# Another table of places for five interleaved stages of a token pipeline on one core

## The chip, the cores and the metric

The kernel runs on one core of one Trainium2 chip. The core has TensorE (matmuls), VectorE, ScalarE and GpSimd, each with its own in-order queue of instructions, and SyncE, whose queue issues all the DMAs here. The metric is the device time of one execution in microseconds (us); lower is better.

## What is computed

The input x is 32 images of 96 channels and 56x56 pixels. Layer 0 is a convolution block (1x1 to 576 planes, depthwise 3x3, 1x1 back to 96, each with ternary weights and a batch norm, then the sum with x). Layer 1, with which this document deals, works on the 3136 pixels of an image as tokens:

```
t = tokens(x)                                  # 3136 tokens x 96 channels
h = relu(bn(layernorm(t) @ w1.T))              # 192 channels
X = fft(h over tokens)
xr = relu(X.real * rd - X.imag * idg + rb);  xi = relu(X.imag * rd + X.real * idg + ib)
t = t + bn(ifft(xr + 1j * xi).real @ w2.T)
t = t + ffn(layernorm(t))                      # 96 -> 384 -> relu -> 96, quantised
```

## The kernel before

A first part computes batch statistics and the convolution block and ends about 2564 us into the execution. The change does not touch it. The second part, `tokens_stage`, is a software pipeline over the 32 images. It has `NB + LAGS - 1 = 36` turns. In turn `tau` each engine's program walks the steps `s` from 0 to 1999 (`NT = 2000`) and at each one emits the items whose entry in the dictionary `PLACES` is `s + 2000 * lag`, for image `tau - lag`. A place between 4000 and 5999 thus belongs to the image that came in two turns earlier. The places set nothing but the order of the instructions in each engine's queue: an instruction starts when those ahead of it on its engine are done and its semaphores have arrived. Items are written here with their index in the list, as `w1 0` for the first entry of `w1`.

The items of one image, in the order of its data:

- `load_in`, `act_bn3`, `pool_y` (7 chunks of 448 tokens): load, scale (ScalarE, L1562) and add (GpSimd, L1606) the tokens into `y`; `store_t` saves them.
- First layer norm, in two halves (`0` has four chunks, `1` three): `mean1` (TensorE, L1291) and `square1` (L1296) put the means of the tokens and of their squares into the PSUM banks `L0` and `L1`; `act_mean1` squares the mean (L1530), `dve_var1` forms the variance (VectorE, L1661) and clips it (L1663), `act_std1` takes the root (L1497), and `row1` copies the result by four (or three) DMAs into the 97th partition of `y` (L1208). `mean1 1` waits until `dve_var1 0` has read the banks.
- `w1` (14 items, TensorE, L1412) multiplies `y` with the weights and gives the standard deviation in an extra column. `w1 0` waits for the DMAs of `row1 0`, `w1 8` for those of `row1 1`. Then `dve_rstd1` (L1688), `act_h` (relu and scale, L1556), `stage1` (L1421), `act_a` (L1549) and `store_a`, in two-item steps. The next `w1` waits for `act_h` (one bank).
- `load_b`, then six `spectrum` items (L1367, L1364), which wait for it; `act_scaled`, `dve_real`, `pool_imag`, `act_relu`, `dve_fold` (L1657).
- `w2`, `dve_wz` (L1736), `stage3` (L1382), `dve_c` (L1744), eight times in one bank, each waiting for the one before; `store_c`, `load_d`.
- `stage4` (7, TensorE, L1392) and `dve_residual` (L1712), by turns; the second layer norm (`mean2`, `square2`, `act_mean2`, `dve_var2`, `act_std2`, `dve_rstd2`, `spread_mean`, `spread_rstd`, `dve_centre`, `dve_norm`).
- `mlp1` (21, TensorE, L1348) into two banks by turns, so that each waits for the copy `act_h16` (L1487) of the one two earlier; `dve_bias1` (L1669), `dve_relu1` (7, L1676), which `mlp2` (7, L1403) waits for; `act_o`, `dve_bias2`, `pool_out`, `store_out`. `load_t` of the next image waits for `pool_out`.

TensorE's queue of a middle turn around the first layer norm, from `spectrum 0` on, is: `spectrum 0`, `stage3 6`, `spread_rstd 3`, `w2 7`, `mlp1 18`, `stage3 7`, `mlp1 19`, `mlp2 5`, `mlp1 20`, `spectrum 1`, `mean1 0`, `square1 0`, `mlp2 6`, `mean1 1`, `square1 1`, `spectrum 2`, `stage4 0`, `w1 0`, `stage4 1`, `w1 1`, `w2 0`.

Of the kernel before, what the change touches and what calls it, by code (L numbers as in the profile page):

```python
# [98 lines left out]
def build(nc, x4, cw1, g1, b1, cw2, g2, b2, cw3, g3, b3, aw1, bn1g, bn1b, bn1m, bn1v, ar, ai, arb, aib,  # L99
# [13 lines left out]
    with keep:  # L113
# [909 lines left out]
        with st:  # L1023
# [3 lines left out]

NT = 2000
LAGS = 5
PLACES = {'load_in': (0, 5, 11, 13, 31, 260, 387),  # L1030
 'act_bn3': (0, 42, 113, 215, 625, 753, 862),
 'pool_y': (117, 138, 236, 263, 315, 872, 920),
 'store_t': (784,),
 'act_square1': (1194, 1813),
 'mean1': (1711, 1749),
 'square1': (1712, 1775),
 'act_mean1': (1755, 1818),
 'dve_var1': (1712, 1848),
 'act_std1': (1814, 2175),
 'row1': (1940, 2121),  # L1040
 'w1': (1830, 1876, 1971, 1986, 2153, 2228, 2366, 2404, 2471, 2538, 2683, 2812, 2935, 3041),
 'dve_rstd1': (1845, 1916, 2020, 2091, 2258, 2326, 2355, 2380, 2523, 2668, 2701, 2834, 2989, 3049),
 'act_h': (1855, 1991, 2023, 2081, 2159, 2317, 2408, 2577, 2656, 2803, 2826, 2898, 2964, 3105),
 'stage1': (1964, 1983, 2094, 2202, 2347, 2371, 2453, 2483, 2703, 2826, 2889, 3009, 3114, 3129),
 'act_a': (2006, 2043, 2109, 2188, 2343, 2526, 2638, 2742, 2851, 2879, 2934, 3018, 3117, 3158),
 'store_a': (2068, 2199, 2282, 2591, 2702, 3054, 3085),
 'load_b': (3343, 3361, 3379, 4116),
 'spectrum': (3436, 3658, 3780, 4224, 4433, 4801),
 'act_scaled': (3527, 3739, 3984, 4317, 4626, 4873),
 'dve_real': (3532, 3730, 4006, 4345, 4696, 5015),  # L1050
# [36 lines left out]

def tokens_stage(nc, st, NB, x, out, z3_d, t_d, a_d, c_d, t1_d, t4_d, g2_d, g3_d, mean_w, s3, w1a, w2p, w2q, w2shift,
# [721 lines left out]
```

## Time and profile before

| | before |
|---|---|
| median of 3 runs | 5309.86 us (5309.28 to 5315.02) |
| the profiled execution | 5309.28 us |
| its span, first to last instruction | 5307.5 us |
| tokens stage within it | about 2564 to 5307.5 us |
| TensorE busy over the span | 94% |
| mean granted TensorE clock | 0.96 |

The profile is of one execution. Its page gives busy times by engine, the chain of work that ended last and the costliest groups of instructions; the trace behind it answers questions on one stretch, one line or one wait. The granted clock is 1.00 when TensorE runs at 2.4 GHz and 0.50 when it runs at 1.2 GHz.

### The profile page before, as it was taken

The page shows a single profiled execution, that of the slowest core. Times are in us where ns is not written, and L with a number is a line of the kernel's source. Part 1 is how long each engine was busy: PE and PEld are TensorE (multiplying, and loading weights), DVE is VectorE, ACT ScalarE, POOL GpSimd, SP SyncE. Part 2 cuts the span into 40 slices and gives each one's busy share as a digit, 9 for nine tenths or more (in the row PEclk, how much of TensorE's full clock was granted, in tenths as well). Part 3 has the DMA queues.
Part 4 walks back from the last instruction along what each step waited for, and adds up shares of the span by engine and source line. Part 5 has one row for each costly group of instructions (what it writes and reads, how often), then busy time and mean ns, then how long its engine had stood idle before and what let it go on. Part 6 is the DMA issues. An engine that isn't in the chain of part 4 may idle for free.

```text
span 5307.5 us, 146982 instructions
## 1 busy us (share of the span) xinstructions
PE 4996.8 (94%) x59604; PEld 3331.4 (63%) x59604; DVE 3699.8 (70%) x6406; ACT 3513.3 (66%) x5895; POOL 2520.6 (47%) x1508
## 2 busy tenths in 40 slices
PE   8989999999999989999589999999999999999997
PEld 8955555555555544444366677776776766776763
DVE  1166776776778757777257877877877778778775
ACT  4455665665666578888367777777776777777762
POOL 0067777777777756666223333333333333333321
PEclk9989999999999999999799999999999999999996
DMA  7656776777777699999456656656666566566541
GB/s 162 161 149 178 190 188 177 191 191 182 184 192 184 166 361 418 416 416 417 155 153 179 176 168 180 179 168 176 181 173 175 173 183 176 175 177 176 168 138 48
DMA packets 500652, 1061.12 MB, mean 200 GB/s; under 512 B 178048, under 2 KB 346976, under 8 KB 466976
## 3 DMA queue, kind: packets, MB, share of 16 engines
q1 hardware_dynamic: 499984, 1051.72, 66.5%
q8 instruction: 479, 7.85, 0.6%
q14 instruction: 189, 1.55, 0.1%
HBM read 552.39 MB, written 478.94 MB: 194 GB/s over the span
## 4 chain that ended last, share of the span: by engine, by line
PE 40%; DVE 6%; issue 3%; DMA 1%; ACT 1%; SPq 0%; DVEq 0%; POOL 0%; POOLq 0%; ACTq 0%
PE bank_w L1412 6%; PE bank_s L1421 5%; PE bank_x L1367 5%; PE bank_l L1321 4%; PE bank_o L1392 3%; PE bank_c L1375 3%; PE bank_c L1376 3%; PE bank_c L1382 2%; PE bank_l L1348 2%; PE bank_o L1403 2%; DVE h L1669 1%; DVE zp L1657 1%; PE bank_l L1309 1%; PE bank_x L1364 1%; PE bank_l L1315 1%
## 5 line engine op out<-in xcount | busy, mean ns | idle before, releaser
L762 POOL TENSOR_TENSOR hlo<-h,hhi 128x1682 f16<-128x1682 f32 x288 | 977.6, 3394 | 375.5 <-DVE hhi L815 375.5
L775 DVE BATCH_NORM_STATS2 stats<-z 128x6 f32<-128x392 f32 x1152 | 597.1, 560 | 434.2 <-ACT z L715 424.1
L725 ACT ACTIVATE h<-c1ps,s 128x1568 f32<-128x1568 f32 x288 | 479.3, 1664 | 627.5 <-PE c1ps L641 627.5
L673 PE MATMUL dwps<-hhi,taps 64*64 64x392 f16 x13824 | 691.7, 331 | 7.5 <-issue 7.4
L673 PE MATMUL dwps<-hlo,taps 64*64 64x392 f16 x13824 | 684.3, 328 | 5.7 <-issue 5.7
L1613 POOL TENSOR_TENSOR s_plus<-d_minus,imag_scaled 128x448 f32<-128x448 f32 (+1 forms) x192 | 210.8, 1098 | 810.1 <-ACT imag_scaled L1472 807.0
L920 ACT ACTIVATE z2m<-z2m,s 128x784 f32<-128x784 f32 x512 | 489.7, 1029 | 103.0 <-DMA z2m<-z_scratch 102.2
L1622 POOL TENSOR_TENSOR onat<-tb,o 96x448 f32<-96x448 f32 x224 | 235.8, 1053 | 669.0 <-DVE o L1682 669.0
L673 PEld LDWEIGHTS dwps<-hhi,taps 64*64 64x64 f16 x13824 | 381.0, 106 | 248.3 <-issue 102.1
L944 POOL TENSOR_TENSOR h_split<-z2m,h_split 128x1568 f16<-128x1568 f32 x128 | 405.3, 3166 | 264.6 <-DVE h_split L983 264.6
L673 PEld LDWEIGHTS dwps<-hlo,taps 64*64 64x64 f16 x13824 | 405.6, 106 | 187.3 <-issue 9.5
L1556 ACT ACTIVATE h<-bank_w,rt 112x192 f32<-112x192 f32 x896 | 329.0, 423 | 209.4 <-DVE rt L1688 202.4
L1487 ACT ACTIVATE h<-bank_l 128x448 f16<-128x448 f32 x672 | 342.1, 547 | 151.5 <-PE bank_l L1348 147.6
L1606 POOL TENSOR_TENSOR y<-zin,x_tok 96x448 f32<-96x448 f32 x224 | 254.8, 1149 | 377.1 <-ACT zin L1562 371.5
L1412 PE MATMUL bank_w<-w1a,y 97*112 97x193 f32 x1792 | 388.1, 340 | 15.0 <-ACT h L1556 9.5
L1421 PE MATMUL bank_s<-h,t1c 112*128 112x192 f32 x1792 | 386.5, 338 | 3.4 <-ACT a L1549 3.1
L956 PE MATMUL pps<-z2m,w3T 128*96 128x392 f32 x1024 | 361.0, 495 | 15.3 <-ACT z2m L920 15.3
L193 POOL TENSOR_TENSOR xlo<-xin,x_packed 96x448 f16<-96x448 f32 x224 | 233.8, 1045 | 284.4 <-ACT x_packed L184 284.3
L1421 PEld LDWEIGHTS bank_s<-h,t1c 112*128 112x128 f32 x1792 | 295.7, 192 | 87.7 <-issue 48.3
L1375 PE MATMUL bank_c<-w2p,zp 128*112 128x96 f32 x1856 | 342.1, 266 | 2.3 <-DVE cc L1744 2.2
L1376 PE MATMUL bank_c<-w2q,zq 128*112 128x96 f32 x1856 | 339.1, 265 | 0.0
L1412 PEld LDWEIGHTS bank_w<-w1a,y 97*112 97x112 f32 x1792 | 293.5, 182 | 71.3 <-ACT h L1556 29.4
(226 smaller groups left out, 10684.5 us busy)
## 6 DMA issues: line engine op xcount, KB each, us to landing
z_scratch<-z SPq DMA_DIRECT2D x1152, 196.0 KB, 3.3
z2m<-z_scratch SPq DMA_DIRECT2D x64, 1960.0 KB, 15.9
z2m<-z_scratch SPq DMA_DIRECT2D x64, 1568.0 KB, 11.5
a_scratch<-a SPq DMA_DIRECT2D x224, 384.0 KB, 3.4
bt<-a_scratch SPq DMA_DIRECT2D x96, 672.0 KB, 7.5
c_scratch<-cc SPq DMA_DIRECT2D x128, 336.0 KB, 4.2
d<-c_scratch SPq DMA_DIRECT2D x128, 336.0 KB, 4.2
xa<-in_x_dram SPq DMA_DIRECT2D x32, 1176.0 KB, 7.5
```

The costliest lines, as they stand in the source:

```text
L673: ins = nc.tensor.matmul(dw[64 * j:64 * j + 64, r, g, 0:QN], taps[half, u, da, dx, :, :].rearrange("p y c -> p (y c)"), part[half, s, a0:a ...
L725: nc.scalar.activation(to, src, ACT.Relu, bias=s1[:, 1, u:u + 1], scale=s1[:, 0, u:u + 1]).then_inc(h_ready, 1)
L762: nc.gpsimd.tensor_tensor(to, h, hi, ALU.subtract).then_inc(lo_ready, 1)
L775: nc.vector.bn_stats(stats[:, i, v, at:at + 6], z2[:, v % 3, g, r, :]).then_inc(s_stat, 1)
L920: nc.scalar.activation(v, v, ACT.Relu, bias=s2[:, 1, t:t + 1], scale=s2[:, 0, t:t + 1]).then_inc(h2_ready, 1)
L944: nc.gpsimd.tensor_tensor(lo, h32, hi, ALU.subtract).then_inc(lo_ready, 1)
L956: nc.tensor.matmul(banks[m], w3T[:, t, :], z2m[:, c // 2, 4 * m + t, cols], start=(t == 0), stop=False)
L1375: nc.tensor.matmul(o, zp[:, k1 // 8 % 2, k1 % 8, :], w2p[:, :], start=True, stop=False)
L1376: ins = nc.tensor.matmul(o, zq[:, k1 // 2 % 8, :], w2q[:, e * C:e * C + C], start=False, stop=True)
L1412: ins = nc.tensor.matmul(WB[0:TP, 0, e * (H + 1):(e + 1) * (H + 1)], y[:, par, 2 * g + e, :, :].rearrange("p a b -> p (a b)"), w1a[:, :], ...
L1421: ins = nc.tensor.matmul(SB[:, 0, e * H:e * H + H], t1c[:, 2 * g + e, :], h[:, g % 2, e * H:e * H + H], start=True, stop=True)
L1487: nc.scalar.activation(h16[:, c % 2, q, :], LL[k % 2][:, 0, 0:CH], ACT.Copy).then_inc(h16_done, 1)
```

## The change

Only the numbers in `PLACES` change. No instruction is added, removed or resized, no wait is edited, and each item keeps its engine. The diff, cut to the lists that matter below:

```diff
- 'act_bn3': (0, 42, 113, 215, 625, 753, 862),
- 'pool_y': (117, 138, 236, 263, 315, 872, 920),
- 'mean1': (1711, 1749),
- 'square1': (1712, 1775),
- 'act_mean1': (1755, 1818),
- 'dve_var1': (1712, 1848),
- 'act_std1': (1814, 2175),
- 'row1': (1940, 2121),
- 'w1': (1830, 1876, 1971, 1986, 2153, 2228, 2366, 2404, 2471, 2538, 2683, 2812, 2935, 3041),
- 'act_h': (1855, 1991, 2023, 2081, 2159, 2317, 2408, 2577, 2656, 2803, 2826, 2898, 2964, 3105),
- 'load_b': (3343, 3361, 3379, 4116),
- 'spectrum': (3436, 3658, 3780, 4224, 4433, 4801),
- 'dve_fold': (3679, 3759, 4264, 4677, 4800, 5110),
- 'w2': (3942, 4347, 4470, 4584, 5108, 5225, 5358, 5469),
- 'dve_wz': (4100, 4331, 4510, 4724, 5128, 5218, 5372, 5503),
- 'stage3': (4119, 4403, 4521, 4819, 5164, 5272, 5438, 5514),
- 'dve_c': (4185, 4414, 4609, 4899, 5161, 5275, 5460, 5542),
- 'load_t': (4965, 5127, 5461, 5539, 5823, 5927, 6024),
- 'stage4': (5819, 5871, 5975, 6081, 6143, 6193, 6204),
- 'dve_residual': (5831, 5969, 6058, 6161, 6182, 6300, 6321),
- 'mlp1': (6551, 6573, 6591, 6605, 6723, 6791, 6919, 6926, 6980, 7009, 7069, 7090, 7242, 7244, 7269, 7273, 7342, 7351,
-          7496, 7530, 7628),
- 'act_h16': (6764, 6805, 6806, 6816, 6827, 6839, 6946, 6956, 6972, 7001, 7062, 7094, 7210, 7213, 7243, 7289, 7399,
-             7410, 7610, 7619, 7691),
- 'dve_relu1': (6748, 6969, 7080, 7244, 7326, 7446, 7667),
- 'mlp2': (6834, 6971, 7215, 7326, 7407, 7596, 7739),
- 'act_o': (6901, 7026, 7199, 7478, 7523, 7630, 7816),
- 'store_out': (8159,)}
...
+ 'act_bn3': (341, 496, 576, 750, 888, 1052, 1183),
+ 'pool_y': (362, 517, 597, 771, 909, 1074, 1204),
+ 'mean1': (2073, 2154),
+ 'square1': (2092, 2169),
+ 'act_mean1': (2117, 2210),
+ 'dve_var1': (2135, 2289),
+ 'act_std1': (2171, 2329),
+ 'row1': (2189, 2347),
+ 'w1': (2289, 2391, 2443, 2495, 2569, 2775, 2860, 2933, 3060, 3116, 3234, 3309, 3398, 3460),
+ 'act_h': (2356, 2422, 2474, 2533, 2650, 2830, 2915, 3040, 3098, 3161, 3290, 3367, 3438, 3521),
+ 'load_b': (3765, 3781, 3901, 4264),
+ 'spectrum': (3897, 4032, 4326, 4731, 5023, 5149),
+ 'dve_fold': (4058, 4242, 4649, 5041, 5247, 5516),
+ 'w2': (4511, 4821, 4966, 5189, 5507, 5690, 5795, 5969),
+ 'dve_wz': (4557, 4867, 5029, 5235, 5571, 5736, 5841, 5990),
+ 'stage3': (4678, 4894, 5097, 5289, 5594, 5754, 5864, 6007),
+ 'dve_c': (4722, 4918, 5156, 5334, 5672, 5778, 5928, 6039),
+ 'load_t': (5469, 5531, 5706, 5743, 5963, 6068, 6230),
+ 'stage4': (6371, 6424, 6476, 6551, 6602, 6659, 6712),
+ 'dve_residual': (6397, 6449, 6501, 6576, 6627, 6684, 6737),
+ 'mlp1': (7177, 7183, 7228, 7250, 7260, 7283, 7431, 7437, 7493, 7501, 7546, 7569, 7729, 7735, 7771, 7777, 7834, 7840,
+          7995, 8001, 8026),
+ 'act_h16': (7198, 7210, 7244, 7263, 7275, 7303, 7461, 7484, 7510, 7543, 7559, 7586, 7742, 7754, 7783, 7794, 7847,
+             7857, 8008, 8020, 8052),
+ 'dve_relu1': (7300, 7373, 7549, 7616, 7820, 7887, 8100),
+ 'mlp2': (7361, 7443, 7576, 7647, 7847, 7941, 8127),
+ 'act_o': (7389, 7473, 7601, 7671, 7871, 7981, 8159),
+ 'store_out': (8253,)}
```

The order that results on TensorE, from `spectrum 0` on: `spectrum 0`, `mlp2 5`, `spread_rstd 3`, `w2 7`, `mlp1 18`, `mlp1 19`, `stage3 7`, `mlp1 20`, `spectrum 1`, `mean1 0`, `square1 0`, `mlp2 6`, `mean1 1`, `square1 1`, `w1 0`, `spectrum 2`, `stage4 0`, `w1 1`, `stage1 0`, `stage4 1`. The first layer norm of an image moves from the end of its own turn to the start of the next one, `spectrum 0` with it.

On VectorE the order after `dve_real 0` becomes `dve_bias2 5`, `dve_bias1 18`, `dve_c 7`, `dve_bias1 19`, `dve_fold 0`, `dve_bias1 20`, `dve_relu1 6`, `dve_var1 0`, `dve_real 1`, `dve_bias2 6`, `dve_fold 1`, `dve_var1 1`; before, `dve_fold 0` stood behind `dve_relu1 6`, and `dve_var1 0` right behind it. On ScalarE `act_std1 0` now stands behind `act_o 6`, where it stood ahead of it.

## Rows read from the trace of the kernel before

**Rows 1.** The page, part 1: busy time of each engine

```profile
PE 4996.8 (94%) x59604; PEld 3331.4 (63%) x59604; DVE 3699.8 (70%) x6406; ACT 3513.3 (66%) x5895; POOL 2520.6 (47%) x1508
```

**Rows 2.** Windows: stretch, us, busy of PE, PEld, DVE, ACT, POOL, PEclk, DMA

```profile
2804.90:2886.00 81.10, 77.99 (x546) 56.69 (x544) 63.22 (x121) 59.20 (x116) 28.25 (x27) 0.96 0.61 174
4260.20:4338.40 78.20, 75.00 (x547) 54.94 (x544) 62.34 (x120) 59.15 (x115) 28.43 (x27) 1.00 0.63 181
2726.00:5062.80 2336.80, 2240.14 (x15778) 1652.51 (x15781) 1831.37 (x3476) 1717.16 (x3334) 817.83 (x753) 0.97 0.61 175
```

**Rows 3.** Waits of 3500 to 4960 us (18 turns): total us, times, longest

```profile
PE bank_l L1291 <- DVE va L1661: 30.8, 18, 1.8
...
PE bank_l L1348 <- DVE yq L1702: 10.0, 36, 0.4
PE bank_l L1348 <- ACT h L1487: 9.6, 18, 0.5
```

**Rows 4.** Timeline of one middle turn around the first layer norm

```profile
3531.92 0.94 PE L1296 MATMUL bank_l<-sq,mean_w 96*32 96x448 f32 x8
3532.73 2.09 DVE L1657 SCALAR_TENSOR_TENSOR zp<-d_minus,s_plus 128x448 f32<-128x448 f32 x2
...
3534.74 0.61 DVE L1661 TENSOR_TENSOR va<-bank_l,m2a 128x448 f32<-128x448 f32 x1
...
3535.41 1.02 PE L1291 MATMUL bank_l<-y,mean_w 96*32 96x448 f32 x6 [1.76 <-DVE va L1661]
...
3536.86 2.41 SPq L1208 DMA_DIRECT2D y<-va  x4
3537.86 3.76 PE L1367 MATMUL bank_x<-g2c,bt 112*128 112x112 f32 x16
...
3542.90 0.87 PE L1412 MATMUL bank_w<-w1a,y 97*112 97x193 f32 x4
```

**Rows 5.** Windows between `square1 0` and `w1 0`, in two turns

```profile
4261.96:4265.46 3.50, 2.40 (x15) 0.63 (x16) 3.46 (x7) 3.19 (x6) 2.84 (x2) 1.00 0.59 156
4265.46:4268.98 3.52, 2.78 (x24) 2.59 (x24) 1.95 (x4) 1.15 (x2) 0.00 (x0) 1.00 0.46 104
3532.86:3542.90 10.04, 8.23 (x40) 5.81 (x40) 5.83 (x9) 4.37 (x7) 2.61 (x2) 0.66 0.56 142
```

**Rows 6.** Timeline of a turn whose `w1 0` waited for its row

```profile
4261.02 0.94 PE L1296 MATMUL bank_l<-sq,mean_w 96*32 96x448 f32 x8
...
4262.81 0.61 DVE L1661 TENSOR_TENSOR va<-bank_l,m2a 128x448 f32<-128x448 f32 x1
...
4268.98 0.91 PE L1412 MATMUL bank_w<-w1a,y 97*112 97x193 f32 x4 [0.75 <-DMA y<-va]
```

**Rows 7.** The same three steps in the first turn, with one image alone

```profile
2593.08 1.72 PE L1296 MATMUL bank_l<-sq,mean_w 96*32 96x448 f32 x8
...
2595.45 0.63 DVE L1661 TENSOR_TENSOR va<-bank_l,m2a 128x448 f32<-128x448 f32 x1 [30.77 <-ACT m2a L1530]
...
2600.94 1.63 PE L1412 MATMUL bank_w<-w1a,y 97*112 97x193 f32 x4 [1.60 <-DMA y<-va]
```

**Rows 8.** TensorE's timeline behind two pauses in the drain

```profile
5145.79 0.74 PE L1403 MATMUL bank_o<-hq,fq 128*96 128x448 fp8e5 x3 [1.69 <-issue]
5149.04 3.73 PE L1367 MATMUL bank_x<-g2c,bt 112*128 112x112 f32 x16 [2.51 <-DVE d_minus L1646]
5152.56 1.67 PE L1392 MATMUL bank_o<-t4c,d 128*96 128x112 f32 x8
5155.09 1.01 PE L1392 MATMUL bank_o<-t4c,d 128*96 128x112 f32 x8 [0.85 <-DVE tb L1712]
```

**Rows 9.** Single items behind `mlp1` and `w2`, same timeline as rows 4

```profile
3528.43 0.98 ACT L1487 ACTIVATE h<-bank_l 128x448 f16<-128x448 f32 x2 [0.99 <-PE bank_l L1348]
...
3531.37 1.44 DVE L1676 TENSOR_SCALAR hq<-h 128x1344 fp8e5<-128x1344 f16 x1 [0.18 <-DVE h L1669]
...
3550.81 0.55 DVE L1736 COPY wz<-bank_c 112x384 f32<-112x384 f32 x1
```

More of the change, by code:

```diff
@@ new lines @@
+PLACES = {'load_in': (0, 143, 286, 429, 571, 714, 863),
+ 'act_bn3': (341, 496, 576, 750, 888, 1052, 1183),
+ 'pool_y': (362, 517, 597, 771, 909, 1074, 1204),
+ 'store_t': (1247,),
+ 'act_square1': (1683, 2129),
+ 'mean1': (2073, 2154),
[5 more added lines that the diff above has]
+ 'w1': (2289, 2391, 2443, 2495, 2569, 2775, 2860, 2933, 3060, 3116, 3234, 3309, 3398, 3460),
+ 'dve_rstd1': (2314, 2414, 2466, 2518, 2641, 2820, 2904, 3025, 3084, 3152, 3272, 3331, 3424, 3487),
+ 'act_h': (2356, 2422, 2474, 2533, 2650, 2830, 2915, 3040, 3098, 3161, 3290, 3367, 3438, 3521),
+ 'stage1': (2407, 2459, 2585, 2695, 2877, 2949, 3005, 3132, 3266, 3343, 3414, 3476, 3552, 3630),
+ 'act_a': (2435, 2487, 2634, 2719, 2904, 2973, 3029, 3174, 3313, 3380, 3450, 3533, 3576, 3654),
+ 'store_a': (2502, 2734, 2988, 3189, 3395, 3548, 3669),
+ 'load_b': (3765, 3781, 3901, 4264),
+ 'spectrum': (3897, 4032, 4326, 4731, 5023, 5149),
+ 'act_scaled': (3948, 4079, 4377, 4797, 5068, 5221),
+ 'dve_real': (3995, 4159, 4417, 4835, 5110, 5433),
+ 'pool_imag': (3986, 4118, 4415, 4835, 5103, 5250),
+ 'act_relu': (4030, 4188, 4512, 4866, 5134, 5495),
+ 'dve_fold': (4058, 4242, 4649, 5041, 5247, 5516),
[3 more added lines that the diff above has]
+ 'dve_c': (4722, 4918, 5156, 5334, 5672, 5778, 5928, 6039),
+ 'store_c': (4934, 5351, 5795, 6048),
+ 'load_d': (5035, 5481, 6020, 6241),
+ 'load_t': (5469, 5531, 5706, 5743, 5963, 6068, 6230),
+ 'stage4': (6371, 6424, 6476, 6551, 6602, 6659, 6712),
+ 'dve_residual': (6397, 6449, 6501, 6576, 6627, 6684, 6737),
+ 'act_square2': (6595, 6766),
+ 'mean2': (6621, 6791),
+ 'square2': (6641, 6807),
+ 'act_mean2': (6666, 6843),
+ 'dve_var2': (6698, 6879),
+ 'act_std2': (6728, 6928),
+ 'dve_rstd2': (6752, 6958),
+ 'spread_mean': (6911, 7324, 7611, 7881),
+ 'spread_rstd': (7077, 7379, 7671, 7959),
+ 'dve_centre': (6930, 6944, 7345, 7359, 7638, 7652, 7908),
+ 'dve_norm': (7094, 7137, 7396, 7410, 7688, 7708, 7976),
+ 'mlp1': (7177, 7183, 7228, 7250, 7260, 7283, 7431, 7437, 7493, 7501, 7546, 7569, 7729, 7735, 7771, 7777, 7834, 7840,
+          7995, 8001, 8026),
+ 'act_h16': (7198, 7210, 7244, 7263, 7275, 7303, 7461, 7484, 7510, 7543, 7559, 7586, 7742, 7754, 7783, 7794, 7847,
+             7857, 8008, 8020, 8052),
+ 'dve_bias1': (7216, 7227, 7276, 7284, 7292, 7322, 7478, 7501, 7536, 7583, 7592, 7603, 7760, 7770, 7800, 7811, 7863,
+               7873, 8030, 8042, 8086),
+ 'dve_relu1': (7300, 7373, 7549, 7616, 7820, 7887, 8100),
+ 'mlp2': (7361, 7443, 7576, 7647, 7847, 7941, 8127),
+ 'act_o': (7389, 7473, 7601, 7671, 7871, 7981, 8159),
+ 'dve_bias2': (7427, 7490, 7666, 7702, 7922, 8025, 8188),
+ 'pool_out': (7438, 7502, 7677, 7714, 7934, 8038, 8199),
+ 'store_out': (8253,)}
```

28 lines of the change are left out of this document (removed).

## Prediction, written before the changed kernel ran

> **What bounds the kernel now.** I read the page first. TensorE is busy 94% of the span and no other engine is above 70% [rows 1]. A busy share says little about one stage, so I cut the tokens stage into turns, from one image's `mean1 0` to the next one's. The 29 full turns between the third image and the last take 2336.8 us, 80.58 us each [rows 2]. A typical turn takes 81.1 us and TensorE is busy for 78.0 of it; VectorE has 63, ScalarE 59 and GpSimd 28 us of work. TensorE sets the turn, and what can be gained or lost is its idle time and its clock. One turn without any fall of the clock takes 78.20 us at a clock of 1.00, the typical one 81.10 at 0.96 [rows 2]. So a turn consists of about 75.0 us of work at 2.4 GHz, about 3.2 us of idle time, and 2.4 us on average (80.58 - 78.20) that go to 1.2 GHz.
>
> The waits say where the idle time is [rows 3]. Over 18 turns TensorE waits 30.8 us in `mean1 1` for the variance of the first half, up to 1.8 us each time, and about 20 us for `mlp1` in smaller places. The timeline of one turn shows the consequence [rows 4]: after the pause of 1.76 us, 16 matmuls of a `spectrum` take 3.76 us, against 2.78 us for a `spectrum` and a `stage4` together where the clock holds [rows 5].
>
> The place to look at is therefore the chain of the first half: `square1 0`, squared mean, variance, root, four row DMAs, `w1 0`. It is long, and TensorE's queue decides what covers it.
>
> **The change part by part.** No instruction is added or removed, so the 75.0 us of work per turn stay. Only cover changes.
>
> *The row's chain.* In the typical turn `square1 0` ends at 3532.86. The variance starts at 3534.74, because `dve_fold 0` holds VectorE until then; that is 1.88 us late [rows 4]. From the variance's start to the moment when `w1 0` may start, I have two turns in which `w1 0` did wait for the row: 6.17 us (4262.81 to 4268.98) and 5.49 us with one image alone (2595.45 to 2600.94) [rows 6, 7]. The variance starts 0.65 us after the end of `square1 0` when nothing is in its way [rows 7]. From that end the row is thus ready after 0.65 + 5.49 = 6.1 us at best and 1.88 + 6.17 = 8.05 us at worst. The new VectorE order has `dve_fold 0` (2.09 us) and then `dve_relu1 6` (up to 1.44 us [rows 9]) close ahead of `dve_var1 0`, and both wait for work that TensorE issued only shortly before; `act_std1 0` moves behind `act_o 6`, which waits for `mlp2 6`. I take 8.0 us.
>
> *What covers it.* Before, TensorE had `mlp2 6`, `mean1 1`, `square1 1` (2.40 us of busy time) and `spectrum 2` with `stage4 0` (2.78 us) between `square1 0` and `w1 0`, 5.18 us together [rows 5]. The change puts `w1 0` ahead of `spectrum 2` and `stage4 0`. Left as cover are 2.40 us. Behind the waiting `w1 0` in TensorE's queue stands everything: `spectrum 2` and `stage4 0`, which are ready, and through them `dve_residual 0` and the second layer norm.
>
> *The loss, before.* Typical turn: 10.04 us from `square1 0` to `w1 0` less 5.18 us of work is 4.86 us lost, idle time and half clock together. Best turn [rows 5, 6]: 7.02 - 5.18 = 1.84. The average lies 2.4 above the best by the turn lengths: 4.2 us.
>
> *The loss, after.* 8.0 - 2.40 = 5.6 us (3.7 at 6.1; 5.65 at 8.05). Whether the matmuls in it run at half clock does not matter, as they end before the row is there. What matters is how the clock stands when `w1 0` starts. Two pauses of 1.69 and 2.51 us near each other in the drain are the nearest row: the `spectrum` behind them takes 3.73 us and the `stage4` 1.67 us, against 1.01 us for the same `stage4` one later [rows 8], so about 1.9 + 0.7 = 2.6 us are lost after the pause. The new order has pauses of about 2 and 3.5 us in the same spacing. I take 2.1 us; the bounds are 0 and 3.4, the whole loss of clock of the typical old turn (10.04 us at a clock of 0.66 [rows 5]).
>
> Sum for this place: 5.6 + 2.1 - 4.2 = +3.5 us per turn; bounds 3.7 + 0 - 4.2 = -0.5 and 5.65 + 3.4 - 4.2 = +4.9.
>
> By the Trainium skill ("TensorE: Matmul & The Clock Gate", "Loop structure matters more than you think") a copy by VectorE between matmuls leaves the clock up and a wait for a DMA lets it fall. The trace does not agree with the first half, as the wait of `mean1 1` for VectorE is followed by half clock in most turns [rows 2, 4]. By the page alone only the second pause, the one for the DMA, would bring the clock down, the fall would come later and more of it would lie behind `w1 0`: at the bound of 3.4 us instead of 2.1 the sum would be 39 us higher. I stay with 2.1.
>
> *The other tight places.* In the new order `mlp1 4` stands only one `w1` and one `mlp1` behind `mlp1 2`, and the copy it waits for has `act_scaled 5` ahead of it on ScalarE; `stage3 5` stands behind only two `mlp1` after `w2 5`, while `dve_wz` takes 0.55 us; `w2 6` the same behind `stage3 5`; `mlp2 3` and `mlp2 4` follow soon on the last `mlp1` of their chunk, though a copy (about 0.5 us), a bias and a `dve_relu1` of up to 1.44 us lie between [rows 9]. By counting the items between, I get 0.2 to 0.6 us for each of six places, 2.2 us together. `mlp1 18` and `mlp1 20` keep their waits. A wait in one place gives the next one time, so I take 1.5 us, with bounds 0 and 3 (double the chosen value, as VectorE is the engine with the least room after TensorE).
>
> *Queues of DMAs.* SyncE now issues `row1 0` behind `load_t 5` and `load_in 1`, both free early. `load_b 0` stands behind `load_t 3`, which waits for `pool_out 3`; by the items between, the load would end just when TensorE comes to `spectrum 0`. I cost it at nothing; it is covered by `w2 5`, `w2 6` and their neighbours, and without that cover it would cost 1 to 2 us a turn.
>
> *Fill and drain.* The last place is 8253 instead of 8159, and `mean1 0` 2073 instead of 1711. In the first turns one image alone sets the pace by its chain, which is the same, and at the end the stretch from `stage4 0` of the last image to its `store_out` is a chain that no place shortens. I take zero. It leaves 30 full turns that carry the loss (the 29 and the one in which the last image is in `w1`).
>
> Sum: (3.5 + 1.5) x 30 = +150 us. On the profiled execution's 5309.3 us (0.6 below the median of the runs) that is 5459; I give 5460.
>
> **The rivals.** *Cover is enough after all* (slower, but little): the half clock falls wholly inside the new wait, where nothing runs, and the other places cost nothing: 5.6 - 4.2 = +1.4 us, x 30 = +42, 5352 us. For it: the clock falls in the old turns shortly after the pause, for about the length of the new wait. Against: the drain's two pauses.
>
> *The variance is no longer late* (faster): if `dve_var1 0` starts 0.65 us after `square1 0` and not 1.9, the row comes at 6.1 us, both pauses shrink, and the clock holds: 3.7 - 4.2 = -0.5 us, x 30 = -15, 5294 us. It decides from the point at which wait and half clock together stay below 4.2 us. Against it stands `dve_fold 0`, still ahead of the variance.
>
> *A further wait on top*: `spectrum 0` waits 1 to 2 us for its load, or VectorE, 63 us busy in 80, falls behind by as much. +7.5 us x 30 = +225, 5535 us.
>
> *The change does not do what it says*: the order does not matter since TensorE is full anyway; within 10 us of before. Against it: its queue is strictly in order.
>
> **How the numbers follow.** The forecast's mechanism (5390 to 5510) 0.56; little slower 0.15; faster 0.07; further wait 0.18; no change 0.04. The likeliest is 5460. The range from 5365 to 5545 leaves out the faster case, no change and most of the little-slower case. 0.2% of this time, about 10 us, is what a measurement can tell from no change. Faster 0.07, same 0.04, slower 0.89.
>
> **What the changed profile would show.** A wait of `w1 0` (L1412) for the row's DMA in each turn, 3 to 4 us, among the longest waits of TensorE. The wait of `mean1 1` stays, 1.5 to 2 us between it and `mlp2 6`. `spectrum 2` behind `w1 0` takes over 3 us at a clock of 0.5. Turns take about 85.6 us, with TensorE's work unchanged. The prediction is wrong if `w1 0` waits under 2 us, if the clock is up right behind that wait, or if another wait is larger than this one.

## The result, and the profile of the changed kernel

The change makes the kernel slower: 5502.97 us median of 4 runs (5492.64 to 5525.28) against 5312.44 us for the kernel before on the same chip, a ratio of 1.0358 (95% interval 1.0320 to 1.0397). The profiled execution of after took 5526.98 us, 24 us above the median of its runs; where its trace is compared with that of before, the difference to be explained is 217.7 us and not 190.

The page of the kernel after: busy time (part 1), and the group of `w1` (part 5: busy us, mean ns | idle before, releaser).

```profile
PE 5073.0 (92%) x59604; PEld 3360.4 (61%) x59604; DVE 3675.9 (67%) x6406; ACT 3496.6 (63%) x5895; POOL 2539.9 (46%) x1508
...
L1412 PE MATMUL bank_w<-w1a,y 97*112 97x193 f32 x1792 | 410.7, 354 | 137.1 <-DMA y<-va 102.8
```

TensorE has the same 59604 matmuls as in [rows 1]. The idle time ahead of `w1` is 137.1 us, of which 102.8 are for the row's DMAs; in the page of before the same group had 15.0.

Windows of the kernel after: its 29 full turns, one typical turn of 86.35 us cut at the start of `w1 1`, and within it the stretch from `square1 0` to `w1 0` and from `w1 0` to `w1 1`.

```profile
2758.70:5265.80 2507.10, 2298.78 (x15776) 1664.84 (x15774) 1813.15 (x3477) 1701.85 (x3334) 837.21 (x753) 0.96 0.57 163
...
3788.71:3803.04 14.33, 10.08 (x62) 7.07 (x61) 8.26 (x15) 8.68 (x15) 5.20 (x5) 0.76 0.65 186
3803.04:3875.06 72.02, 68.70 (x488) 50.22 (x486) 54.37 (x106) 49.99 (x101) 23.89 (x22) 1.00 0.56 160
3790.43:3797.04 6.61, 2.37 (x15) 0.68 (x15) 5.45 (x8) 4.20 (x7) 3.89 (x3) 0.91 0.29 90
3797.04:3803.04 6.00, 6.00 (x29) 5.97 (x30) 1.18 (x3) 2.88 (x6) 1.13 (x1) 0.53 0.99 289
```

The typical turn of before, cut at the same `w1 1`:

```profile
3531.12:3544.87 13.75, 11.73 (x70) 7.67 (x68) 9.01 (x15) 6.89 (x13) 3.59 (x3) 0.75 0.67 176
3544.87:3612.27 67.40, 66.31 (x479) 49.72 (x477) 54.25 (x107) 52.35 (x104) 24.70 (x24) 1.00 0.61 174
```

A turn takes 86.45 us on average (2507.10 / 29) where it took 80.58 [rows 2]. The cut shows something that the total does not. `stage4 1` (0.93 us at full clock) stands ahead of the cut before and behind it after. The first piece, with the layer norm and `w1 0`, is therefore 14.33 us against 12.82 for the same work; the second piece, all the other stages, in this turn at full clock, is 71.09 against 67.40. Over all 29 turns, from the starts of `mean1 0` and `w1 1` in each, the means are 14.04 against 12.01 us (+2.0) and 71.49 against 67.64 us (+3.85). By this cut two thirds of what a turn loses lie outside the place of `w1 0`. Of the 3.85 us outside, 1.6 are waits that the trace counts (2.7 against 1.1 us a turn) and 0.7 are lost to a lower clock (0.8 against 0.1); the remaining 1.6 us show in neither.

What TensorE waited for in the 29 turns of after (us in total, times, longest):

```profile
PE bank_w L1412 <- DMA y<-va: 94.4, 29, 4.0
PE bank_l L1348 <- ACT h L1487: 25.7, 55, 0.6
PE bank_o L1403 <- issue: 22.9, 22, 1.1
PE bank_w L1412 <- ACT h L1556: 15.8, 30, 0.5
PE bank_x L1367 <- DMA bt<-a_scratch: 14.9, 20, 1.4
PE bank_c L1375 <- DVE cc L1744: 11.2, 29, 0.4
...
PE bank_l L1291 <- DVE va L1661: 5.1, 7, 1.3
```

And in the 29 of before, the rows that changed:

```profile
PE bank_l L1291 <- DVE va L1661: 48.8, 29, 1.8
...
PE bank_l L1348 <- ACT h L1487: 15.5, 29, 0.5
...
PE bank_w L1412 <- ACT h L1556: 3.6, 14, 0.3
```

The wait for the variance nearly went (48.8 to 5.1), and the row's DMAs took its place with 94.4 us, 3.26 a turn. New beside it are `mlp2 6` (0.8 a turn; the profile names "issue", a wait without a releaser that it can see, but `mlp2 6` starts 0.1 us after the end of the `dve_relu1 6` whose values it reads), a second kind of wait of `w1` for its bank (0.5), `spectrum 0` for its load (0.5, up to 1.4) and `w2 6` (0.4).

The timeline of the typical turn of after, its first 13 us, to be held against [rows 4]:

```profile
3788.94 1.15 DVE L1657 SCALAR_TENSOR_TENSOR zp<-d_minus,s_plus 128x448 f32<-128x448 f32 x2
...
3789.49 0.94 PE L1296 MATMUL bank_l<-sq,mean_w 96*32 96x448 f32 x8
...
3790.52 0.86 DVE L1676 TENSOR_SCALAR hq<-h 128x1344 fp8e5<-128x1344 f16 x1 [0.18 <-DVE h L1669]
...
3791.29 0.62 DVE L1661 TENSOR_TENSOR va<-bank_l,m2a 128x448 f32<-128x448 f32 x1
...
3791.48 0.74 PE L1403 MATMUL bank_o<-hq,fq 128*96 128x448 fp8e5 x3 [1.06 <-issue]
...
3793.44 2.40 SPq L1208 DMA_DIRECT2D y<-va  x4
...
3797.04 1.62 PE L1412 MATMUL bank_w<-w1a,y 97*112 97x193 f32 x4 [3.19 <-DMA y<-va]
...
3798.47 3.59 PE L1367 MATMUL bank_x<-g2c,bt 112*128 112x112 f32 x16
...
3801.85 1.35 PE L1392 MATMUL bank_o<-t4c,d 128*96 128x112 f32 x8
```

`dve_fold 0` was done when `square1 0` ended at 3790.43. `dve_relu1 6` ran from 3790.52 for 0.86 us, and the variance started 0.87 us after the end of `square1 0`, not 1.88 as before. `w1 0` waited 3.19 us, and everything up to `w1 1` ran at a clock of 0.53.

Where the 217.7 us of the profiled executions went, by the starts of `mean1 0`: 8.7 ahead of the first image's `mean1 0` (2591.4 to 2600.1; over the traces of all kernels here this start lies between 2586 and 2601 us, and the code in front of it is the same), 16.4 and 7.7 in the first two turns, 29 x 5.87 = 170.2 in the full ones, and 14.7 from the last `mean1 0` to the end, of which one turn's 5.9 belongs to the full turns.

### The profile page after: what moved, and what is told of

It is laid out like the page before. It is cut to its first block, busy times and chain, and to the rows that moved or that the text cites. A ratio compares the mean times of both kernels' runs of the same rounds, so it can differ in the third digit from the quotient of the medians.

```text
span 5525.2 us, 146982 instructions
## 1 busy us (share of the span) xinstructions
PE 5073.0 (92%) x59604; PEld 3360.4 (61%) x59604; DVE 3675.9 (67%) x6406; ACT 3496.6 (63%) x5895; POOL 2539.9 (46%) x1508
## 4 chain that ended last, share of the span: by engine, by line
PE 35%; ACT 5%; DMA 4%; issue 4%; DVE 3%; SPq 1%; POOL 1%; DVEq 0%; POOLq 0%; ACTq 0%
PE bank_w L1412 5%; PE bank_s L1421 5%; PE bank_x L1367 4%; PE bank_o L1392 4%; PE bank_l L1321 4%; DMA bt<-a_scratch 3%; PE bank_c L1375 2%; PE bank_c L1376 2%; PE bank_x L1364 2%; PE bank_o L1403 2%; PE bank_l L1348 2%; ACT h L1487 1%; PE bank_c L1382 1%; DMA y<-va 1%; PE bank_l L1309 1%
## 5 line engine op out<-in xcount | busy, mean ns | idle before, releaser
L920 ACT ACTIVATE z2m<-z2m,s 128x784 f32<-128x784 f32 x512 | 489.3, 1029 | 103.1 <-DMA z2m<-z_scratch 102.8
L1412 PE MATMUL bank_w<-w1a,y 97*112 97x193 f32 x1792 | 410.7, 354 | 137.1 <-DMA y<-va 102.8
L1613 POOL TENSOR_TENSOR s_plus<-d_minus,imag_scaled 128x448 f32<-128x448 f32 (+1 forms) x192 | 231.9, 1208 | 470.2 <-ACT imag_scaled L1472 470.2
L1669 DVE TENSOR_SCALAR h<-h,fqb 128x448 f16<-128x448 f16 x672 | 302.1, 468 | 121.4 <-ACT h L1487 108.2
L1549 ACT ACTIVATE a<-bank_s 128x384 f32<-128x384 f32 x448 | 220.3, 492 | 216.0 <-PE bank_s L1421 215.8
```

The source lines that it names most:

```text
L920: nc.scalar.activation(v, v, ACT.Relu, bias=s2[:, 1, t:t + 1], scale=s2[:, 0, t:t + 1]).then_inc(h2_ready, 1)
L1412: ins = nc.tensor.matmul(WB[0:TP, 0, e * (H + 1):(e + 1) * (H + 1)], y[:, par, 2 * g + e, :, :].rearrange("p a b -> p (a b)"), w1a[:, :], ...
```

## Experiments

Each changed a few places of one of the two kernels, or one loop. "Stretch" is the time from `mean1 0` to `w1 1`, "rest" that from `w1 1` to the next `mean1 0`, both means over the 29 full turns; before has 12.94 and 67.64, after 14.04 and 72.42. In experiments 1, 7 and 8 `w1 0` and `w1 1` stand side by side, so there the cut is at `w1 2`, where after has 16.1 and 70.3.

**1. `w1 0` behind `stage4 0`, in the kernel after.**

```diff
- 'w1': (2289, 2391, ...
+ 'w1': (2372, 2391, ...
```

> The changed kernel with one place moved: w1 0 stands behind spectrum 2 and stage4 0 again. Theory A (the wait for the row is the main cost): the wait of w1 0 for its DMA falls from 3.2 us to under 1 us and the half clock then lies over spectrum 2 as in the kernel before; turns get 2 to 3 us shorter, 30 turns, so 5400 to 5440 us instead of 5503. Theory B (the loss is spread over many tight places, and the row's wait only absorbs them): the idle time comes back elsewhere, 5480 to 5500 us.

Measured: 5674.52 us against 5315.95, ratio 1.0678 (1.0653 to 1.0703): 170 us slower than after, which neither theory had. Cut at `w1 2`, the stretch is 20.3 us (+4.2) and the rest 71.7 (+1.3). The timeline shows the wait that took over:

```profile
3209.26 2.41 SPq L1208 DMA_DIRECT2D y<-va  x4
...
3211.78 0.51 SPq L1237 DMA_DIRECT2D tb<-t_scratch  x1
3212.40 0.35 SPq L1230 DMA_DIRECT2D d<-c_scratch  x1
...
3216.05 1.81 PE L1392 MATMUL bank_o<-t4c,d 128*96 128x112 f32 x8 [4.24 <-DMA d<-c_scratch]
```

`stage4 0` needs the data of `load_d 3`, whose place (6241) is behind `row1 0` (2189, so 189 within the turn) on SyncE. It is issued only when the row's four DMAs (2.41 us) and a `load_t` are through. In the kernel after, the wait of `w1 0` hid that this load too is late. In the kernel before `load_d 3` stood ahead of `row1 0`. Undoing the place of `w1 0` alone cannot give the time back.

**2. `w1 0` ahead of `spectrum 2` and `stage4 0`, in the kernel before.** The one part of the change on which the prediction rests, alone.

```diff
- 'w1': (1830, 1876, ...
+ 'w1': (1778, 1876, ...
```

> The kernel before with one place moved: w1 0 goes ahead of spectrum 2 and stage4 0, nothing else. Theory A: w1 0 waits 3 to 4 us for its DMA in each turn and the matmuls behind it run at 1.2 GHz; the turn grows from 80.6 to 83 or 84 us, 5375 to 5420 us. Theory B: 5310 to 5330 us, since the old order elsewhere has room.

Measured: 5432.05 us, ratio 1.0221 (1.0195 to 1.0246), about 117 us slower than before and 12 us above the range of theory A. Stretch 17.05, rest 67.54: the loss of 4.1 us a turn lies wholly in the stretch.

```profile
3574.75 0.94 PE L1296 MATMUL bank_l<-sq,mean_w 96*32 96x448 f32 x8
...
3577.58 0.61 DVE L1661 TENSOR_TENSOR va<-bank_l,m2a 128x448 f32<-128x448 f32 x1
...
3583.63 1.63 PE L1412 MATMUL bank_w<-w1a,y 97*112 97x193 f32 x4 [2.49 <-DMA y<-va]
...
3590.43 1.01 PE L1392 MATMUL bank_o<-t4c,d 128*96 128x112 f32 x8 [0.85 <-DVE tb L1712]
```

Here the variance starts 1.89 us after the end of `square1 0` (3575.69), and `w1 0` 7.94 us after it; over the 29 turns the mean is 7.5, against the predicted 8.0. So with the old order on VectorE the price was nearly right. The mechanism is shown: the wait for the row's DMAs, half clock behind it, and nothing lost elsewhere. `stage4 1`, right behind `stage4 0`, waits another 0.85 us for `dve_residual 0`; in the kernel after, `w1 1` and `stage1 0` stand between the two.

**3. The wait filled, in the kernel after.** The matmuls of `square1 1` are issued four times with the same values; TensorE gets about 2.3 us more work in the wait. Line numbers behind it are higher by 2.

```diff
-        for q, c in enumerate(chunks_of(r)):
+        for _ in range(1 + 3 * r):
+            for q, c in enumerate(chunks_of(r)):
```

> The changed kernel with the matmuls of square1 1 issued four times over (the same values are written again), so that TensorE works for 2.3 us of the row's wait. Nothing else can start earlier by it. If the half clock behind w1 0 comes from the idle time in the wait, it goes: up to 2.8 us per turn, 5420 to 5460 us. If the clock falls for another reason, or the waiting time alone is what costs: 5500 us or a little more.

Measured: 5512.98 us, ratio 1.0373 (1.0351 to 1.0395), against 1.0358 for after: no difference that the intervals show.

```profile
3275.32 3.18 PE L1297 MATMUL bank_l<-sq,mean_w 96*32 96x448 f32 x24
...
3279.69 0.91 PE L1414 MATMUL bank_w<-w1a,y 97*112 97x193 f32 x4 [1.19 <-DMA y<-va]
...
3280.44 1.94 PE L1369 MATMUL bank_x<-g2c,bt 112*128 112x112 f32 x16
...
3282.96 1.01 PE L1394 MATMUL bank_o<-t4c,d 128*96 128x112 f32 x8 [0.59 <-DMA d<-c_scratch]
```

With the wait at 1.19 us `w1 0` and `spectrum 2` run at full clock (0.91 and 1.94 us, against 1.62 and 3.59), and at once `stage4 0` waits for its load, as in experiment 1. The stretch is 0.95 us shorter, and the rest 0.97 us longer. The half clock was moved more than removed: the clock costs 0.8 us a turn in the stretch and no longer 3.0, but 2.0 in the rest and no longer 0.8. So the work added in the wait was free. What removing the half clock from the whole turn would give, this experiment does not show.

**4. `dve_var1 0` ahead of `dve_fold 0`, in the kernel before.**

```diff
- 'dve_fold': (3679, 3759, ...
+ 'dve_fold': (3713, 3759, ...
```

> The kernel before with dve_fold 0 moved behind dve_var1 0. If the old pause of 1.8 us in mean1 1 comes from VectorE's fold, it shrinks to about 0.8 us, as in the one turn of before where the fold stood in the way for a shorter time; the clock then holds in most turns. Gain 1.0 us of wait and up to 2.4 us of clock per turn: 5210 to 5270 us. If the pause alone shrinks and the clock falls all the same: about 5280 us. If the later fold delays w2 0: 5310 us or more.

Measured: 5336.37 us, ratio 1.0042 (1.0025 to 1.0058): 22 us slower and not 40 to 100 faster. That is the time of the third case, but not its mechanism. The wait of `mean1 1` fell to 0.6 us, and a later one of 2.0 us appeared, as the fold now stood directly behind the variance and ahead of what `spectrum 2` needs (waits of 18 turns):

```profile
PE bank_x L1367 <- DVE d_minus L1646: 36.4, 18, 2.0
PE bank_l L1291 <- DVE va L1661: 11.3, 18, 0.7
```

**5. Three `act_h` ahead of `act_a`, in the kernel after.** Meant to shorten the chain from `w1` to `w1` over the one bank.

```diff
- 'act_h': (2356, 2422, 2474, 2533, 2650, 2830, 2915, 3040, ...
+ 'act_h': (2356, 2422, 2474, 2533, 2633, 2830, 2903, 2972, ...
```

> The changed kernel with act_h 4, 6 and 7 moved ahead of act_a 2, 4 and 5 on ScalarE. If the longer first turns (80 and 78 us against 64 and 71) come from act_h standing behind the copy of a stage1 that was issued after the w1 it belongs to, the first two turns get 10 to 25 us shorter together, and the wait of w1 8 (0.5 us in each turn) goes: 5465 to 5485 us. If the first turns are long because of the half clock or of the load for spectrum 0, nothing changes: 5500 us.

Measured: 5626.02 us, ratio 1.0580 (1.0548 to 1.0613): 123 us slower than after, outside both expected cases, with stretch 13.9 and rest 76.2.

```profile
3331.74 2.95 DVE L1730 RECIPROCAL rrow<-rrow 96x448 f32<-96x448 f32 x1 [0.21 <-ACT rrow L1502]
3334.74 0.73 ACT L1556 ACTIVATE h<-bank_w,rt 112x192 f32<-112x192 f32 x2 [3.04 <-DVE rt L1688]
...
3336.00 0.89 PE L1421 MATMUL bank_s<-h,t1c 112*128 112x192 f32 x4 [2.05 <-ACT a L1549]
```

`act_h 7` waits for `dve_rstd1 7`, which stands behind a reciprocal of 2.95 us on VectorE; `act_a 5`, which was ready, now stands behind `act_h 7`, and TensorE behind `act_a 5`. A slow item on one in-order queue reached TensorE through a second one.

**6. `load_b` earlier, in the kernel after.**

```diff
- 'load_b': (3765, 3781, 3901, 4264),
+ 'load_b': (3700, 3702, 3901, 4264),
```

> The changed kernel with load_b 0 and 1 issued ahead of load_t 2 and 3. The wait of spectrum 0 for its load (0.4 to 1.4 us, in about half of the turns, and each time with a longer stretch of half clock in the worst of them) goes. If that wait brings the turns of 88 to 91 us about, 5465 to 5490 us; if it only stands for the lost clock, 5495 to 5505 us.

Measured: 5496.09 us, ratio 1.0344 (1.0323 to 1.0366); the interval overlaps that of after. In the trace the wait of `spectrum 0` is gone (0.6 us in 17 turns), and the rest is 71.38 us, 1.04 less: 0.4 us less of waits and 0.6 less lost to the clock. After has three turns of 90 to 91 us, each with 6.2 to 6.3 us lost to the clock in the rest; here no turn is longer than 88.3. In time 7 us are seen, within the scatter. The profiled execution of after, 24 us above its median, may have more of these turns than its other runs; no run here shows it.

**7. `w1 0` behind `stage4 0`, and `load_d 3` ahead of `row1 0`, in the kernel after.**

```diff
- 'w1': (2289, ...        - 'load_d': (5035, 5481, 6020, 6241),
+ 'w1': (2372, ...        + 'load_d': (5035, 5481, 6020, 6150),
```

> The changed kernel with w1 0 behind stage4 0 as in the first experiment, and load_d 3 moved ahead of row1 0 in SyncE's queue. That experiment showed a second wait of the same stretch: stage4 0 waits 4 to 6 us for the load of d, which stands behind the row's DMAs and load_t 6. If these two waits, side by side, are the cost of the new order around the first layer norm, moving both away gives back 2 to 3 us per turn: 5400 to 5440 us. If the row's DMAs, now behind load_d 3, come as much later as load_d comes earlier, the time stays at 5490 us or more.

Measured: 5512.61 us, ratio 1.0374 (1.0347 to 1.0401). The 170 us of experiment 1 are gone, and nothing more. Cut at `w1 2`, the stretch is 15.3 us (-0.8) and the rest 71.3 (+1.0). The row's wait is mostly gone too, and `w1` waits for its bank instead (waits of 17 turns), above all `w1 1` with 2.2 us for `act_h 0`, which stands behind `act_std1 1` on ScalarE:

```profile
PE bank_w L1412 <- ACT h L1556: 46.8, 35, 2.6
```

**8. The same, and `act_h 0` ahead of `act_std1 1`.**

```diff
- 'act_h': (2356, ...
+ 'act_h': (2320, ...
```

> The changed kernel with w1 0 behind stage4 0, load_d 3 ahead of row1 0, and act_h 0 ahead of act_std1 1. With the first two alone a third wait came up: w1 1 waits 2.2 us for act_h 0, which stands on ScalarE behind act_std1 1, which waits for VectorE. If the new order's loss at the first layer norm is these gates side by side, with the last one gone the turns fall by 2 to 4 us: 5390 to 5440 us. If TensorE's time comes back in another place, 5480 to 5510 us.

Measured: 5491.88 us, ratio 1.0336 (1.0314 to 1.0358). Cut at `w1 2`, the stretch is 14.6 us (-1.5) and the rest 71.4 (+1.1); the turn is still 86.0 us. The waits of the same 17 turns show why little was gained:

```profile
PE bank_w L1412 <- ACT h L1556: 42.8, 47, 1.4
```

The row and the load of `d` are out of the way, but the third gate is not. `w1` waits 2.5 us a turn for its bank, hardly less than the 2.8 of experiment 7, and 0.5 in after: `w1 1`, right behind `w1 0`, waits 1.1 us for `act_h 0` even when nothing stands ahead of it. And as in experiment 3 the clock costs more in the rest, 2.1 us a turn where it was 0.8.

**9. `dve_fold 0` behind `dve_real 1`, in the kernel before.** Experiment 4 with the fold placed where nothing waits for it soon.

```diff
- 'dve_fold': (3679, 3759, ...
+ 'dve_fold': (3758, 3759, ...
```

> The kernel before with dve_fold 0 moved behind dve_real 1, one item further than in the experiment with the variance first. There the wait of mean1 1 fell from 1.8 to 0.6 us and came back as 2.0 us in spectrum 2, which waits for dve_real 1. With real 1 ahead of the fold both should be short (0.6 and under 0.6 us), and if the clock then holds, 5230 to 5290 us. If the clock falls all the same, or another item waits for the fold: 5300 to 5340 us.

Measured: 5238.23 us (5234.65 to 5241.23), ratio 0.9860 (0.9840 to 0.9880). It beats both kernels, by 1.4% and 4.8%.

The window of its 29 full turns:

```profile
2728.10:5005.20 2277.10, 2188.12 (x15775) 1604.91 (x15773) 1802.33 (x3478) 1714.22 (x3334) 812.42 (x753) 0.99 0.63 179
```

Its timeline in the same place as [rows 4]:

```profile
3280.35 0.94 PE L1296 MATMUL bank_l<-sq,mean_w 96*32 96x448 f32 x8
...
3282.70 0.95 PE L1291 MATMUL bank_l<-y,mean_w 96*32 96x448 f32 x6 [0.62 <-DVE va L1661]
...
3284.41 2.01 PE L1367 MATMUL bank_x<-g2c,bt 112*128 112x112 f32 x16
...
3287.55 0.91 PE L1412 MATMUL bank_w<-w1a,y 97*112 97x193 f32 x4 [0.36 <-DMA y<-va]
```

The wait of `mean1 1` is 0.62 us and no longer 1.76, `spectrum 2` takes 2.01 us and no longer 3.76, and a turn takes 78.52 us (2277.10 / 29).

**10. `w1` and `stage1` by turns, in the kernel after.** Three `stage1` each ahead of the `w1` that stood in front of them.

```diff
- 'stage1': (2407, 2459, 2585, 2695, 2877, 2949, 3005, 3132, ...
+ 'stage1': (2407, 2459, 2568, 2695, 2859, 2949, 3005, 3115, ...
```

> The changed kernel with stage1 2, 4 and 7 moved ahead of w1 4, 6 and 9, so that w1 and stage1 alternate on TensorE as in the kernel before more than as in pairs. In the first turn one image's 14 w1 and stage1 pass through alone, and from the first w1 to the first spectrum it took 60.4 us against 44.1 before. If the pairs cause that, the first turn gets 5 to 15 us shorter and the full turns stay: 5485 to 5500 us. If the length comes from act_h and act_a alone, nothing changes: 5503 us.

Measured: 5484.75 us (5479.3 to 5492.3), ratio 1.0330 (1.0311 to 1.0350). The full turns keep their length (86.15 us); the first turn, with one image alone, is shorter. It is shown here as a window, first of this kernel:

```profile
2586.30:2657.80 71.50, 45.74 (x189) 32.77 (x189) 6.85 (x22) 29.93 (x60) 10.12 (x9) 0.62 0.47 145
```

then of after:

```profile
2600.10:2680.40 80.30, 51.31 (x192) 37.41 (x195) 6.85 (x22) 29.86 (x60) 10.14 (x9) 0.54 0.43 129
```

and of before:

```profile
2591.40:2655.40 64.00, 43.03 (x192) 31.12 (x196) 6.77 (x22) 29.95 (x60) 10.16 (x9) 0.69 0.49 151
```

The first turn gives back 8.8 us. With the second one (75.5 against 78.3 us) it is 11.6 of the 24 us that the first two turns had lost, but the second turn lies between 71 and 78 us in the variants of after whatever was moved. Where one image alone sets the pace, the order decides how long `w1` waits for its bank.

**11. Experiments 2 and 9 together, in the kernel before.** Separates the place of `w1 0` from the rest of the table.

```diff
- 'w1': (1830, ...        - 'dve_fold': (3679, ...
+ 'w1': (1778, ...        + 'dve_fold': (3758, ...
```

> The kernel before with both single edits: w1 0 ahead of spectrum 2 and stage4 0 (as in the kernel after), and dve_fold 0 behind dve_real 1. With the variance no longer late, the stretch from mean1 0 to w1 1 should be about as long as in the kernel after, 14.0 us plus 0.93 us for the stage4 1 that stands in it here: 2.0 us longer than in the kernel before. The rest of the turn keeps the old order. Theory A (two thirds of the change's loss lie in the other short waits of the turn, outside this stretch): the rest stays at 67.6 us, the turn is about 82.5 us, the time about 5365 us (5345 to 5390). Theory B (the place of w1 0 costs nearly the whole loss, whatever the variance does): about 5430 us or more, as with w1 0 moved alone. Theory C (without the late variance the clock holds behind the one pause that is left): under 5320 us.

Measured: 5397.45 us (5388.18 to 5402.79), ratio 1.0163 (1.0140 to 1.0185). Stretch 15.84, rest 67.53.

```profile
3575.13 0.62 DVE L1661 TENSOR_TENSOR va<-bank_l,m2a 128x448 f32<-128x448 f32 x1 [0.78 <-ACT m2a L1530]
...
3580.58 1.63 PE L1412 MATMUL bank_w<-w1a,y 97*112 97x193 f32 x4 [3.06 <-DMA y<-va]
...
3587.11 1.01 PE L1392 MATMUL bank_o<-t4c,d 128*96 128x112 f32 x8 [0.85 <-DVE tb L1712]
```

The rest stayed as in the kernel before, as theory A had it. The stretch is 0.87 us longer than A expected, all of it the wait of `stage4 1` known from experiment 2. That accounts for 26 of the 32 us by which A's time was missed, and the measured time lies 7 us outside the range that A gave. B, from 5430 us, was missed by 33 us and C, under 5320, by 77. The kernel with `w1 0` at the new place and the old rest is about 87 us slower than before (0.0163 of its time), less than half of the loss of after.

**12. `dve_fold 0` behind `dve_real 1`, in the kernel after.**

```diff
- 'dve_fold': (4058, 4242, ...
+ 'dve_fold': (4160, 4242, ...
```

> The kernel after with dve_fold 0 behind dve_real 1, the edit that made the kernel before 74 us faster. dve_relu1 6 and dve_var1 0 no longer wait for the fold, so the pause of 1.06 us ahead of mlp2 6 should go and the row should be ready up to 0.2 us earlier; the wait of w1 0 takes over what mlp2 6 gave up, since the chain from square1 0 to w1 0 sets the place. Theory A (the chain decides, and the DMA's pause alone brings the clock down): the turn shortens by 0 to 0.4 us, 5490 to 5505 us. Theory B (the pause for VectorE is what brings the clock down, as in the kernel before): the clock lost falls from 3.8 to under 2 us a turn and the time to 5440 us or less. Theory C (spectrum 2 now waits for the late fold or w2 0's data comes late): over 5515 us.

Measured: 5528.52 us (5526.36 to 5531.81), ratio 1.0416 (1.0398 to 1.0434): 26 us slower than after, the two intervals just apart. None of the three theories had this with its mechanism: C had the time, but `spectrum 2` does not wait in the trace.

```profile
3362.63 0.95 PE L1291 MATMUL bank_l<-y,mean_w 96*32 96x448 f32 x6 [0.69 <-DVE va L1661]
...
3367.79 1.63 PE L1412 MATMUL bank_w<-w1a,y 97*112 97x193 f32 x4 [3.46 <-DMA y<-va]
```

The pause ahead of `mlp2 6` went, 0.69 us came ahead of `mean1 1`, `w1 0` starts 7.5 us after the start of `square1 0` as in after, and half clock follows it as before. The stretch is 14.29 us and the rest 72.66; the clock took 4.9 us a turn and not 3.8. Why it did is open.

## Why the prediction came out as it did

5460 us were predicted in a range of 5365 to 5545, and 5503 were measured. The direction was right, and the mechanism is there, but it carries a third of what a turn loses. The sum, +150 against +190 us, hides errors of both signs: on the profiled execution the place was taken 45 us too high, the rest of the turn 70 too low, and the fill and drain, with 33 us, at zero. That the total came close is in part luck. One step failed outright: the stages behind the place were taken as nearly unharmed.

*The row's chain, 8.0 us: too long by 1.3.* From the end of `square1 0` to `w1 0` it took 6.61 us in the typical turn and 6.6 on average. The prediction argued that `dve_fold 0` and `dve_relu1 6` would hold the variance, and took 2.09 and 1.44 us for them. But the fold was done by then, and `dve_relu1 6` held the variance for only about 0.2 us more than the 0.65 us [rows 7]. Both were also shorter, 1.15 and 0.86 us in the typical turn; why they were is not shown. With its old order on VectorE experiment 2 shows 7.94 us in one turn and 7.5 on average; with the variance in time experiment 11 shows 6.18 (3574.40 to 3580.58) and 6.5. Both bounds (6.1 and 8.05) held, and the choice between them failed. Counting which items stand ahead says little; when each of them has its data decides. The rival "variance not late" was thus half true: the variance came nearly in time, and the kernel was slower all the same. The wait for the row stayed, half clock came behind it, and the rest of the turn lost more than either.

*The cover, 2.40 us*: 2.37 busy. *The loss behind the wait, 2.1 us*: from `w1 0` to `w1 1` 5.55 us on average, for work of 3.53 at full clock (0.75 from `w1 0` to `spectrum 2` in experiment 3, and 2.78 [rows 5]), 2.0 lost.

*The place in all, +3.5*: it gave 4.3 + 2.0 - 4.4 = +1.9 us a turn, and +2.0 with the 0.1 that `mean1 0` and `square1 0` took longer. The 4.3 is the average time from `square1 0` to `w1 0` less the cover; the 4.4 is the loss in the stretch of before, predicted as 4.2. Alone, in the old table, the same edit costs 4.1 (experiment 2): the late variance, and the wait of `stage4 1` that the new order avoids, make up the difference.

*The other tight places, +1.5: this is the step that failed.* The rest of the turn gave +3.85 us. From start to start of the instructions, with each idle time counted to the item that ends it, by item, per turn:

| item in the rest of the turn | change, us |
|---|---|
| `mlp1` | +0.70 |
| `stage3` | +0.90 |
| `w2` | +0.62 |
| `mlp2` | +0.22 |
| `w1` 1 to 13 | +0.83 |
| `spectrum` | +1.03 |
| spreads of mean and root | +0.21 |
| `stage1`, `stage4`, `mean2`, `square2` | -0.68 |

The four kinds of places that the prediction had named give 2.4 us; it had counted 2.2 and cut them to 1.5, since "a wait in one place gives the next one time". For these short waits no such discount was due. `w1` for its bank was not considered: `w1 1` to `w1 13` now stand nearer to one another than `dve_rstd1`, `act_h` and the next `w1` take. The load of `spectrum 0` was costed at nothing "by the items between"; it gave waits of up to 1.4 us in 20 of 29 turns, and the spectra's 1.03 us. The price named for lost cover, 1 to 2 us, was right. Experiment 11 agrees: with `w1 0` at its new place the old rest keeps its 67.5 us, and the turn loses 2.8 of the 5.9 us, of which 0.9 are a wait of `stage4 1` that after does not have. The new rest with the old place was not tried in a form in which no other gate took over (experiments 1, 7 and 8).

*Queues of DMAs.* The prediction looked at what stands ahead of `row1 0` on SyncE, and not at what stands behind it. `load_d 3` is now there, and experiment 1 shows that `stage4 0` would wait 4.2 us for it if `w1 0` did not wait first.

*Fill and drain, zero:* 24 us in the first two turns and 9 at the end. The argument was that a chain which is the same takes the same time. It did not: the queue's order alone makes TensorE wait longer in the first turn (80.3 against 64.0 us), and its clock falls to 0.54. Experiment 10 gives up to half of it back. What makes the other half wasn't tried.

*What the profile was to show.* `w1 0` waits for the row 29 times, 3.26 us on average (predicted 3 to 4): right, and the largest wait. Half clock behind it, 3.59 us for `spectrum 2` at 0.53: right. The wait of `mean1 1` of 1.5 to 2 us, itself or through `mlp2 6`: it was 1.0 on average. Turns of 85.6 us: 86.45.

*The clock.* The wait of `mean1 1` for VectorE is what brings the clock down in the kernel before. It was 1.75 us or more in 26 of the 29 turns, and the clock fell behind it in 23 of these; in the two turns with 0.8 us it did not. Experiment 9 shows it by the edit: a wait of 0.62 us in place of 1.76, idle time per turn almost unchanged (3.0 against 3.3 us), and the time lost to the clock 0.44 and no longer 2.55 us. The Trainium skill ("TensorE: Matmul & The Clock Gate", "Loop structure matters more than you think") says that VectorE's copy of a result does not break the warmth of the matmuls, and it says so of a loop in which the next matmuls follow immediately. Here TensorE stands still for 1.76 us until VectorE is done, so the prediction was wrong to hold the trace against that statement. Read as a rule for this wait too, it would have let experiment 9 gain only the idle time, 0.3 us a turn; it gained 2.1. The same section says that a wait for a DMA, of 8 us in its example, lets the clock fall. Experiment 12 agrees for a shorter one: after 0.69 us for VectorE and 3.46 for the DMA the clock fell as in after. In three turns of experiment 9, waits of 1.6 to 2.2 us for the DMA left it up.

*What stays open.* Experiments 7 and 8 took the row and the load of `d` away as gates and ended within 12 us of after. But `w1` then waited 2.5 to 2.8 us a turn for its bank, and the clock cost 1.1 to 1.3 us more in the rest. So they do not show what the turn would be without a long gate in the stretch, nor which of the short waits would have to go together to get back to 80.6 us.

## What to carry to other kernels

In a hand-ordered pipeline with in-order queues, price a new order by cutting the turn into pieces and comparing each piece's length, not by its longest wait: a late item can hide that the next one is late as well, and what the rest lost in short pieces (3.85 us a turn) outweighed the place with the longest wait (2.0 us). For each item on a critical chain ask when what stands ahead of it has its data; a count of instructions gave 8.0 us for 6.6. And if an engine with room to spare holds up one short item, move the long item that holds it to where nobody waits for it soon: that single place gained 74 us in the kernel before. In the kernel after, where a DMA's wait stood behind the short item, the same move gained nothing (experiment 12).

## What the runs showed of the hardware

- A pause of TensorE of 1.76 us in a turn of otherwise dense work was followed by half clock in most turns, with 3.76 us for a `spectrum`; in a turn of experiment 9, pauses of 0.62 and 0.36 us left it at full clock, with 2.01 us. In a turn of experiment 3, pauses of 0.72 and 1.19 us also left it up.
- The length of a pause alone did not decide. In seven turns of experiment 9 `w1 0` waited 1.6 to 2.4 us for its DMA; the clock fell behind four of these waits (2.38, 2.06, 2.40 and 1.57 us) and stayed at 1.00 behind the other three (1.63, 2.23 and 2.16 us).
- The reciprocal of 96x448 fp32 values took 2.95 us on VectorE, where a tensor operation of the same size took 0.6, and held up ScalarE and TensorE through their queues (experiment 5).
- Four row DMAs took SyncE 2.4 us to issue, and every load behind them started later by that (experiment 1).
